# Twelve filler products between the gate logits and the running sums of a mixer, attention and expert kernel

**Trace summary.** One profiled execution on the slowest core, in us unless ns is written; L12 is line 12 of the kernel. 1 busy time (PEld: TensorE's weight loads), 2 busy tenths in 40 slices (PEclk: granted clock), 3 DMA queues, 4 the chain that ended last, 5 costly groups with the idle time before them and its releaser, 6 DMA issues.

```text
span 103.7 us, 1580 instructions; the slowest of 8 cores (98.1 to 103.7 us)
## 1 busy us (share of the span) xinstructions
PE 90.9 (88%) x529; PEld 73.9 (71%) x529; DVE 59.0 (57%) x178; ACT 41.6 (40%) x105; POOL 41.4 (40%) x72
## 2 busy tenths in 40 slices
PE   5976995999999999998699984999999999999900
PEld 1263583776569768965599343999999899999800
DVE  3889529865011734121980483188869658677871
ACT  4550729600043472604351554363372582535200
POOL 5249750138001264580047009994029296000040
PEclk9998599999655589999755578558999999999996
DMA  0699198999800002607200000800000000000002
GB/s 11 156 286 320 36 284 167 244 277 319 318 19 0 0 0 33 273 6 216 88 0 0 0 0 0 268 36 0 6 0 0 0 0 0 9 0 0 0 0 101
DMA packets 3656, 9.01 MB, mean 87 GB/s; under 512 B 560, under 2 KB 1984, under 8 KB 3648
## 3 DMA queue, kind: packets, MB, share of 16 engines
q1 hardware_dynamic: 3648, 8.91, 28.3%
HBM read 8.63 MB, written 0.28 MB: 86 GB/s over the span
## 4 chain that ended last, share of the span: by engine, by line
PE 58%; DVE 24%; ACT 5%; issue 4%; DMA 4%; POOL 1%; POOLq 1%; SPq 0%; DVEq 0%
PE ps L1137 5%; PE ps L1114 5%; DMA x_tm<-in_x 4%; PE ps L1228 4%; PE ps L1229 4%; PE ps L995 3%; PE ps L1234 3%; PE ps L950 2%; ACT hh L541 2%; DVE hbuf L860 2%; PE ps L952 2%; PE ps L1099 2%; PE ps L951 2%; PE ps L1096 2%; DVE xn L572 2%
## 5 line engine op out<-in xcount | busy, mean ns | idle before, releaser
L381 POOL TENSOR_TENSOR wl<-raw,wh 128x512 fp32r<-128x512 f32 x21 | 26.4, 1287 | 21.7 <-ACT wh L437 21.7
L346 POOL TENSOR_TENSOR rstd<-rstd,minus_half 128x1 f32<-128x1 f32 x8 | 4.4, 554 | 29.8 <-DVE rstd L568 29.7
L1228 PE MATMUL ps<-xh,wh 128*128 128x256 f32 x56 | 15.6, 307 | 0.5 <-ACT xh L519 0.5
L1229 PE MATMUL ps<-xh,wl 128*128 128x256 f32 x56 | 15.4, 302 | 0.0
L1228 PEld LDWEIGHTS ps<-xh,wh 128*128 128x128 f32 x56 | 11.9, 213 | 0.7 <-ACT xh L519 0.7
L1229 PEld LDWEIGHTS ps<-xh,wl 128*128 128x128 f32 x56 | 11.9, 213 | 0.0
L957 PE MATMUL ps<-still 128*128 128x512 bf16 x25 | 10.7, 596 | 1.3 <-DVE still L575 1.3
L437 ACT ACTIVATE wh<-raw 128x512 fp32r<-128x512 f32 x21 | 11.7, 617 | 0.0
L541 ACT ACTIVATE hh<-hbuf 128x256 fp32r<-128x256 f32 x14 | 5.8, 419 | 12.9 <-DVE hbuf L860 12.9
L1234 PE MATMUL ps<-xl,wh 128*128 128x256 f32 x56 | 9.8, 301 | 0.0
L864 DVE TENSOR_TENSOR hl<-hbuf,hh 128x256 fp32r<-128x256 f32 x14 | 6.3, 456 | 6.0 <-ACT hh L541 6.0
(11 more groups left out here) (211 smaller groups left out, 173.0 us busy)
## 6 DMA issues: line engine op xcount, KB each, us to landing
raw<-in_moe_w SPq DMA_DIRECT2D x7, 768.0 KB, 8.0
win<-in_win_t SPq DMA_DIRECT2D x1, 512.0 KB, 5.7
toep<-arev SPq DMA_DIRECT2D x2, 256.0 KB, 3.4
sw<-in_smallw SPq DMA_DIRECT2D x1, 334.0 KB, 6.5
row<-in_rows SPq DMA_DIRECT2D x1, 259.0 KB, 6.3
x_tm<-in_x SPq DMA_DIRECT2D x1, 256.0 KB, 4.2
cx_t<-in_ctx_t SPq DMA_DIRECT2D x1, 256.0 KB, 6.2
wout<-in_wout_t SPq DMA_DIRECT2D x1, 256.0 KB, 6.4
```

The lines of the kernel that those rows point to most:

```text
L381: gp.tensor_tensor(wl[e][:, m], raw[:, e % RAW_SLOTS, m], wh[e][:, m].bitcast(F32), ALU.subtract).then_inc(s_wl, 1)
L1228: te.matmul(o, wh[e][:, m, c, fs], xh[:, c, :], start=m + c == 0, stop=False)
L1229: te.matmul(o, wl[e][:, m, c, fs], xh[:, c, :], start=False, stop=False)
```

**Old kernel.**

| what | us |
|---|---|
| median of two timed executions | 112.02 (111.56 to 112.48) |
| the profiled execution's own time | 105.38 |
| its span on the slowest core, core 5 | 103.7 |
| spans of the eight cores | 98.1 to 103.7 |
| TensorE matmul busy, core 5 | 90.9 (88%) |
| VectorE busy, core 5 | 59.0 (57%) |
| mean granted TensorE clock, core 5 and core 3 | 0.842 and 0.898 |

**Computes.**

```python
x = _layernorm(x + _L0_attn_ref(x, ...), axis=-1)              # state-space mixer
x = _layernorm(x + _L0_xattn_ref(x, ctx_1024, ctx_1024, ...), axis=-1)
x = _layernorm(x + _L0_ffn_ref(x, ...), axis=-1)               # 6 experts, top 2, and a shared one

# the part of _L0_xattn_ref on which the change bears (8 heads of 32)
gate_in = jnp.concatenate([q, k, v], axis=-1)
ig = jnp.transpose(gate_in @ igate_w.T + igate_b, (0, 2, 1))
fg = jnp.transpose(gate_in @ fgate_w.T + fgate_b, (0, 2, 1))
log_f_cum = jnp.cumsum(jax.nn.log_sigmoid(fg), axis=-1)
log_fg_mat = log_f_cum[:, :, :, None] - log_f_cum[:, :, None, :]
log_D = jnp.where(ltr, log_fg_mat + ig[:, :, None, :], -jnp.inf)
max_log_D = jnp.max(log_D, axis=-1, keepdims=True)
D = jnp.exp(log_D - max_log_D)
C = (jnp.einsum('bhsd,bhtd->bhst', qh, kh) / jnp.sqrt(jnp.float32(dh))) * D
```

**Patch.** Four filler products are put ahead of the gate logits, two behind the logits of each tile, and two behind the running sums of each tile: 4 + 2 x 2 + 2 x 2 = 12, each of 512 columns in bf16, into a bank of PSUM that the scores of the second tile's second head group write later (bank 3).

```diff
             pe.wait_ge(s_tri, 2)
             pe.wait_ge(s_all, 1)
+            keep_awake(SCORES[1][1], 4)
             for t in range(T):
                 gate_logits(t)
+                keep_awake(SCORES[1][1], 2)
             for t in range(T):
                 sum_forget(t)
+                keep_awake(SCORES[1][1], 2)
             pe.wait_ge(s_kbd, 16 * HG)
             scores(0)
```

**Outcome.** Faster: a run takes 0.83% less time than it did.

| | before | after |
|---|---|---|
| median of the timed executions | 111.03 us (42) | 105.1 us (44) |
| lowest and highest | 105.3 and 113.68 us | 103.48 and 106.54 us |
| ratio, only executions near the fastest of each kernel | | 0.9917 (95%: 0.9879 to 0.9955) |
| the profiled execution's own time, its span | 105.38, 103.7 us | 105.1, 103.4 us |

The kernel became faster: by 0.8% in the ratio, and by 5.3% in the medians (105.1 against 111.03).

A forecast was written before the change was run, and what follows sets the result against it. TensorE was taken to bound the kernel where the change acts; fillers add 3.9 us at a low stretch, 1.8 us comes back, net about 2 us, taken as 1.6: 113.6 us, range 110.0 to 115.8 us.

The forecast's parts named there:

- What bounds the kernel there: From the copy of q_t to the first decays, TensorE bounds the kernel, vector work hidden; score products take 2.01 us.
- The price of the fillers at full clock: Twelve fillers among back-to-back TensorE products add 2.6 less 0.35 us of idle time, or 2.3 us.
- The fillers can't prevent this low stretch; they can only shorten it: On core 5 the clock halves at about 26.8 us, before the first new product, returning within 36 to 37 us.
- When the clock comes back: Counted from 28.7 us, return at about 32.5 us, some 3.7 us later, with eight fillers at half clock, four at full.
- the fillers' return: Running sums and scores, about 3.5 us at half clock until 36.4 us, would take half: 1.8 us back.
- The way to the other side: Clock back at about 30.5 us and kept through the next idle gaps: some 3 us more saved, about 109.5 us.

**Why the prediction was wrong.**

The prediction was 113.6 us, 1.6 us above the 112.02 us of the kernel before, from a sum of about 2 us of loss. Measured: 105.1 us median against 111.03, and a ratio of 0.992 between the shortest executions of the two kernels. It missed both the direction and the range, which began at 110.0 us. The main cause of the outcome is that the kernel before often holds one core at half clock for far longer than its profile showed, 24 us in an execution of 111.93 us, and that the fillers end such stretches early: no low stretch that begins near 25 us is over 7 us long in the profile of after.

**What bounds the kernel there: right.** TensorE works back to back from the gate logits through the scores, and the fillers push everything behind them.

**The price of the fillers at full clock: right.** 2.3 us were forecast, 2.6 less the 0.35 us in which TensorE waited for q_t anyway. 2.15 us were measured on a core at full clock, and such cores went from some 98.3 to 100.2 us.

**"The fillers can't prevent this low stretch; they can only shorten it": right.** After the change five cores still fell near 25 us.

**When the clock comes back: mis-sized.** The forecast was 32.5 us, after eight fillers at half clock, taken from twelve fillers in a row elsewhere. It left out that the gate logits of the first tile stand between the fourth and the fifth filler: on the slowest core of after the fifth began only at 31.64 us, so eight don't fit in before 32.5 us. The clock came back at about 29.1 us on one core and 31.5 us on the slowest one, with four fillers at half clock behind it. The low stretch shrank from about 10 us to between 3 and 7. That alone brought the stretch to a draw (11.7 and 12.3 us against 11.75), not to 2 us of loss.

**The step that failed: a low stretch of 10 us was taken as what the kernel before does, and so the fillers' return was priced against 10 us.** That length was read off one profiled execution of 105.38 us, while the timed ones had a median of 112.02. Those 6.6 us were seen and put down to nothing; they were only used to trim the loss. They are what the fillers remove. The unchanged kernel, profiled in an execution of 111.93 us, had a core whose clock stayed at half for 24 us, from 27.7 to 51.6 us, and it took 110.2 us, 6.4 us longer in exactly that stretch. Of 144 core spans of the kernel before, 29 were over 106 us; the time is that of the slowest of eight cores, so 17 of 18 executions had one, and took over 109 us. If each core had its chance of 29 in 144 by itself, an estimate gives 83% of executions with such a core; of the 42 timed ones, 32 (76%) took over 109 us. After the change, 0 of 360 core spans were over 104.8 us, while the median core span went only from 102.5 to 101.7 us. The fillers cost 2 us on a core that keeps its clock and little or nothing on one that fell for 10 us anyway, and they remove the 6 us or so that one core in five lost. It was bad luck that the profile had caught one of the short executions, but the longer timed ones stood beside it.

**The way to the other side** was named as an early return at about 30.5 us, which did happen on some cores, but with 3 us saved by avoiding later gaps. That part didn't: the profiled core after fell again at about 48.6 us and was low for 10 us, as the one before did from 50.5 us. Nor does its time follow from the prediction's own terms: 3 us less than 113.6 us is 110.6 us, not 109.5 us.

What makes the difference, in these places, is the width of the products. With the fillers' places filled by products of 8 columns, TensorE as long occupied, the clock of one core stayed low for 48 us and the kernel took 118.67 us. With only the four fillers ahead of the gate logits it took 106.22 us, so they carry most of it; with only the eight others 108.43 us. The kernel before took 110.89 us beside the first of these runs, and 111.27 us beside the other two. The Trainium skill, in "TensorE: Matmul & The Clock Gate" (Part 1: The HAM clock gate), calls the throttled state the default, out of which activity releases the array, and says that the moment of release depends on where in a freely running window the first matmul lands. The traces agree in that the moment differs between cores in the same work: after the four fillers the clock was back at 29.1 us on one core and at 31.5 us on another. They narrow down the activity: wide products released the clock where narrow ones, with TensorE as busy, didn't. The Trainium skill also says, in "Trainium Kernel Development and Optimization" (Performance Expectations), that the busy time of matmuls is a bad metric for how close a kernel is to roofline; here TensorE shows 1.00 busy in the very microseconds in which its clock falls.

What stays open: whether the eight later fillers are worth their cost, since they weren't run side by side with the four alone; why the shortest executions of the two kernels differ by just 0.8%, which no single row explains, as the two profiled stretches are a draw; whether every span over 106 us of the kernel before comes from a long low stretch, since only one such core was profiled; and the cause of the fall itself. With six fillers put among the narrow products before it, one core of eight fell instead of five in one profile, but the median was 113.95 us, against 110.89 us for the kernel before; the core that fell in the profile stayed low for 14 us, though five wide products in a row stood behind its fall, from 26.78 to 28.89 us. So width alone doesn't bring the clock back, and why four products somewhat later, behind the turn of x, do so is open too.

**What to carry to other kernels.**

When the timed executions are clearly longer than the profiled one, the profile is of an untypical execution: look at the span of each core over many executions before anything is priced, since a program on eight cores is timed by its slowest core. Filler products may pay where the clock ought to come back, soon behind a run of narrow products and ahead of the dense work, and they should be wide; here four of 512 columns did most of what twelve did, while six placed some microseconds earlier left the median no shorter. So the place has to be tried out. Their fixed cost on the lucky cores doesn't show in the time as long as it stays below the loss of the unlucky ones.

**What the runs showed of the hardware that wasn't expected.**

- The clock falls while TensorE is shown 1.00 busy, with products of 8 and 128 columns (core 3 after, 24 to 25 us: clock 0.84 on the way from 1.00 to 0.50).
- Products of 8 columns with the same weights follow one another every 28 ns at half clock (60 in 1.65 us). With such products in the fillers' places one core's clock stayed low for 48 us, where the stretches near there in the kernel before lasted 10 or 24 us.
- The mean granted clock of a core doesn't sort the spans: 0.843 went with 110.2 us and with 103.8 us in one execution, as low time costs only where TensorE sets the pace.
